# A count-matrix builder on one core: one-hot tables of two items interleaved by column, and the store engine's table reads taken four cells at a time

### Which function is being tuned?

```python
edge_index = jnp.stack([src, dst])

def gin_conv(x, W, b, src, dst):                                   # layer 0, twice
    agg = jax.ops.segment_sum(x[src], dst, num_segments=N)
    return (x + agg) @ W + b

messages = x[src] + x[dst] + edge_attr                             # layer 1
out = jax.ops.segment_sum(messages, dst, num_segments=x.shape[0])

edge_input = jnp.concatenate([x[row], x[col], edge_attr, d_raw], axis=-1)   # layer 2
h = jax.nn.silu(edge_input @ ew1 + eb1)
m_ij = jax.nn.silu(h @ ew2 + eb2)
agg = jax.ops.segment_sum(m_ij, row, num_segments=x.shape[0])

msg = norm[:, None] * (xc @ W1.T + b1 + xr * xc @ W2.T + b2)       # layer 3
agg = jax.ops.segment_sum(msg, row, num_segments=n)

x = _layernorm(x + layer(x), axis=-1)                              # after each layer
```

### What does the change do?

`iota_b` and `iota_wide` hold each number twice, side by side. `shift` and a new tile `low` hold a batch's 8 numbers as 4 pairs. The one-hot tables are laid out as 4 pairs by columns by 2: the two items of a pair alternate from column to column. The compare therefore reads, for each column, the two adjacent numbers of a pair in place of one repeated number. `low` is a 16-bit copy, made by an instruction of its own; before, the upper half of the 32-bit number in `ends` was read in place. `hot_far` now waits for `shift` and `low` (`shifted` counts to 2 a turn). TensorE reads each item's table with a step of two elements, as weights and as moving data.

ACT loads `until`, `plane` and `cell` for 4 slots at once (`slots_row`), at slots 0 and 4 of a loop turn of 8.

```diff
+HALF = 4
-            nc.gpsimd.iota(k["iota_wide"][:], [[1, SUPER]], base=0, channel_multiplier=0,
+            nc.gpsimd.iota(k["iota_wide"][:], [[1, SUPER], [0, 2]], base=0, channel_multiplier=0,
...
-    k["iota_wide"] = ctx.enter_context(nc.sbuf_tensor("c_iota_wide", [P, SUPER], FP16))
+    k["iota_wide"] = ctx.enter_context(nc.sbuf_tensor("c_iota_wide", [P, SUPER, 2], FP16))
...
-        shift = [sb(f"shift{s}", [P, BATCH], FP16) for s in range(BATCHES)]
-        hot_far = [sb(f"hot_far{s}", [P, BATCH, P], BF16) for s in range(BATCHES)]
-        hot_near = [sb(f"hot_near{s}", [P, BATCH, SUPER], FP16) for s in range(BATCHES)]
+        shift = [sb(f"shift{s}", [P, BATCH // 2, 2], FP16) for s in range(BATCHES)]
+        low = [sb(f"low{s}", [P, BATCH // 2, 2], BF16) for s in range(BATCHES)]
+        hot_far = [sb(f"hot_far{s}", [P, BATCH // 2, P, 2], BF16) for s in range(BATCHES)]
+        hot_near = [sb(f"hot_near{s}", [P, BATCH // 2, SUPER, 2], FP16) for s in range(BATCHES)]
...
+        def slots_row(engine, name, it, s, low, top, why):
+            _, values = nc.values_load_multi_w_load_instructions(
+                rows[name][0:1, ds(it * RING + s, HALF)], engines=[engine], min_val=low, max_val=top,
+                skip_runtime_bounds_check_because=why)
+            return values
...
-                    dve.tensor_tensor(shift[s][:], ends[s][:, :, 1], base[:, at], ALU.subtract).then_inc(shifted[s], 1)
-
-
-                    low = ends[s][:].bitcast(BF16)[:, :, 1]
-                    dve.tensor_tensor(hot_far[s][:], bc(k["iota_b"][:], 1, BATCH), bc(low, 2, P),
+                    dve.tensor_tensor(shift[s][:].rearrange("p q e -> p (q e)"), ends[s][:, :, 1], base[:, at], ALU.subtract).then_inc(shifted[s], 1)
+
+                    dve.tensor_copy(low[s][:].rearrange("p q e -> p (q e)"), ends[s][:, :, 0]).then_inc(shifted[s], 1)
+                    dve.wait_ge(shifted[s], it * 2 + 2)
+                    dve.tensor_tensor(hot_far[s][:], bc(k["iota_b"][:], 1, BATCH // 2), bc(low[s][:], 2, P),
                                       ALU.is_equal).then_inc(hots_made[s], 1)
-                    dve.wait_ge(shifted[s], it + 1)
-                    dve.tensor_tensor(hot_near[s][:], bc(k["iota_wide"][:], 1, BATCH), bc(shift[s][:], 2, SUPER),
+                    dve.tensor_tensor(hot_near[s][:], bc(k["iota_wide"][:], 1, BATCH // 2), bc(shift[s][:], 2, SUPER),
                                       ALU.is_equal).then_inc(hots_made[s], 1)
...
-                            pe.matmul(p_ring[:, ds(banks[c], 1), :], hot_far[s][:, c], hot_near[s][:, c], start=False, stop=True,
+                            pe.matmul(p_ring[:, ds(banks[c], 1), :], hot_far[s][:, c // 2, :, c % 2], hot_near[s][:, c // 2, :, c % 2], start=False, stop=True,
...
-                    at = ds(it * RING + s, 1)
-                    until = nc.values_load(rows["until"][0:1, at], engines=[ACTIVATION], min_val=1, max_val=ITEMS,
-                                           skip_runtime_bounds_check_because="how many items end the slot")
-                    plane = nc.values_load(rows["plane"][0:1, at], engines=[ACTIVATION], min_val=0, max_val=PLANES - 1,
-                                           skip_runtime_bounds_check_because="a plane of the table")
-                    cell = nc.values_load(rows["cell"][0:1, at], engines=[ACTIVATION], min_val=0, max_val=NB - 1,
-                                          skip_runtime_bounds_check_because="a block of the plane")
-                    act.wait_ge(done, until)
+                    if s % HALF == 0:
+                        until = slots_row(ACTIVATION, "until", it, s, 1, ITEMS, "how many items end the slot")
+                        plane = slots_row(ACTIVATION, "plane", it, s, 0, PLANES - 1, "a plane of the table")
+                        cell = slots_row(ACTIVATION, "cell", it, s, 0, NB - 1, "a block of the plane")
+                    act.wait_ge(done, until[s % HALF])
```

More of the change, by code:

```diff
@@ L169, in _ @@
                            allow_small_or_imprecise_dtypes=True)
-            nc.gpsimd.iota(k["iota_b"][:], [[1, P]], base=0, channel_multiplier=0,
+            nc.gpsimd.iota(k["iota_b"][:], [[1, P], [0, 2]], base=0, channel_multiplier=0,
                            allow_small_or_imprecise_dtypes=True)
-            nc.gpsimd.iota(k["iota_wide"][:], [[1, SUPER]], base=0, channel_multiplier=0,
+            nc.gpsimd.iota(k["iota_wide"][:], [[1, SUPER], [0, 2]], base=0, channel_multiplier=0,
                            allow_small_or_imprecise_dtypes=True)
@@ L719, in alloc_constants @@
     k = {n: ctx.enter_context(nc.sbuf_tensor("c_" + n, s, F32)) for n, s in shapes.items()}
-    k["iota_b"] = ctx.enter_context(nc.sbuf_tensor("c_iota_b", [P, P], BF16))
-    k["iota_wide"] = ctx.enter_context(nc.sbuf_tensor("c_iota_wide", [P, SUPER], FP16))
+    k["iota_b"] = ctx.enter_context(nc.sbuf_tensor("c_iota_b", [P, P, 2], BF16))
+    k["iota_wide"] = ctx.enter_context(nc.sbuf_tensor("c_iota_wide", [P, SUPER, 2], FP16))
     for n, w in (("blk_out", CHUNKS), ("unsorted", 1), ("extra_far", P), ("extra_near", P)):
@@ L1046, in _ @@
                     act.mul(p_ring[:, s], p_ring[:, s], 0.0).then_inc(evicted, 1)
-                    act.dma_start(planes[:, ds(plane, 1), ds(cell, 1)], cells[s][:].unsqueeze(1).unsqueeze(1)).then_inc(stored[s], 16)
+                    act.dma_start(planes[:, ds(plane[s % HALF], 1), ds(cell[s % HALF], 1)], cells[s][:].unsqueeze(1).unsqueeze(1)).then_inc(stored[s], 16)
             for s in range(RING):
```

### What does the profiler show before the change?

One profiled execution on the slowest core, in us unless ns is written; L12 is line 12 of the kernel. 1 busy time (PEld: TensorE's weight loads), 2 busy tenths in 40 slices (PEclk: granted clock), 3 DMA queues, 4 the chain that ended last, 5 costly groups with the idle time before them and its releaser, 6 DMA issues. The chain is left out here.

```text
span 10852.7 us, 167129 instructions
## 1 busy us (share of the span) xinstructions
PE 6041.0 (56%) x43186; PEld 5018.0 (46%) x43187; DVE 5269.9 (49%) x9074; ACT 2228.0 (21%) x4530; POOL 3588.3 (33%) x3345
## 2 busy tenths in 40 slices
PE   0122333333331566665137767677888888788696
PEld 0122333333331311111037667577777777777496
DVE  6666333333331699999224454333333333333344
ACT  0465000000000244444420000111221111121132
POOL 0000777777777000000000000245555554555000
PEclk9999999999999856566568788798999998999697
DMA  0200222222222222222145557222222222222263
GB/s 21 101 0 8 41 40 40 40 40 40 40 40 26 41 52 52 52 52 52 52 165 220 227 219 273 64 75 77 78 77 78 78 78 75 77 79 79 40 222 118
DMA packets 1450866, 876.35 MB, mean 81 GB/s; under 512 B 905023, under 2 KB 1376596, under 8 KB 1425535
## 3 DMA queue, kind: packets, MB, share of 16 engines
q1 hardware_dynamic: 1237570, 639.77, 20.6%
q0 software_dynamic: 106048, 137.48, 6.0%
q10 hardware_dynamic: 107136, 97.57, 2.6%
HBM read 713.06 MB, written 159.27 MB: 80 GB/s over the span
## 5 line engine op out<-in xcount | busy, mean ns | idle before, releaser
L653 POOL DMA_INDIRECT out_records<-scatter_recs,scatter_rows x1650 | 1964.3, 1190 | 1194.4 <-issue 1193.8
L1567 POOL DMA_INDIRECT edge_mlp_b_rows<-b_table,edge_mlp_recs x1664 | 1613.7, 970 | 2045.3 <-DMA edge_mlp_recs<-out_records 1512.9
L712 PE MATMUL scatter_sum<-scatter_attr,scatter_hot 128*128 128x65 f32 x3328 | 810.3, 422 | 1508.0 <-DMA scatter_attr<-in_edge_attr 1244.0
L712 PEld LDWEIGHTS scatter_sum<-scatter_attr,scatter_hot 128*128 128x128 f32 x3328 | 741.0, 328 | 1577.4 <-DMA scatter_attr<-in_edge_attr 1164.5
L1027 PE MATMUL pairs_p_ring<-pairs_hot_near,pairs_hot_far 128*128 128x512 f16 x2256 | 958.2, 575 | 726.3 <-ACT pairs_p_ring L1046 630.3
L1010 DVE TENSOR_TENSOR pairs_hot_near<-c_iota_wide,pairs_shift 128x4096 f16<-128x4096 f16 x282 | 1245.3, 4416 | 0.0
L1682 DVE CAST edge_mlp_hot_t<-edge_mlp_p_hot 128x512 f32<-128x512 bf16 x416 | 287.8, 692 | 1746.5 <-DMA edge_counts<-pairs_cells 979.7
L1027 PEld LDWEIGHTS pairs_p_ring<-pairs_hot_near,pairs_hot_far 128*128 128x128 bf16 x2256 | 276.0, 122 | 1407.7 <-issue 1372.1
L1621 PE MATMUL edge_mlp_p_pre<-edge_mlp_hot_t,edge_mlp_a_blk 128*128 128x128 f32 x3328 | 755.0, 313 | 299.9 <-DVE edge_mlp_hot_t L1682 143.0
L760 DVE TENSOR_TENSOR nodes_wide_sums<-nodes_wide_sums,scatter_sum 128x65 f32 x1664 | 386.0, 232 | 1011.1 <-issue 868.5
L1104 POOL MEMSET sum_x_parts<- 128x192 bf16 x2 | 0.5, 260 | 2444.3 <-POOLq L123 2444.3
(11 more groups left out here) (419 smaller groups left out, 9269.9 us busy)
## 6 DMA issues: line engine op xcount, KB each, us to landing
sum_x_tiles<-edge_counts SPq DMA_DIRECT2D x78, 1536.0 KB, 7.4
edge_mlp_a_blk<-a_table SPq DMA_DIRECT2D x1664, 64.0 KB
edge_counts<-pairs_cells ACTq DMA_DIRECT2D x744, 128.0 KB, 1.7
sum_z_tiles<-edge_counts SPq DMA_DIRECT2D x48, 1920.0 KB, 7.8
sum_y_tiles<-edge_counts SPq DMA_DIRECT2D x39, 1536.0 KB, 7.6
scatter_attr<-in_edge_attr SPq DMA_DIRECT2D x1664, 32.0 KB
sum_x_tiles<-edge_counts SPq DMA_DIRECT2D x26, 1664.0 KB, 9.8
pairs_ends<-out_records SPq DMA_DIRECT2D x2256, 1.0 KB, 1.6
```

Source lines behind the costliest of these rows:

```text
L653: pool.indirect_dma_start(out=out_rec, out_offset=bass.IndirectOffsetOnAxis(ap=rows[s][:, c:c + 1], axis=0), in_=recs[s][:, c], in_offset= ...
L712: mm = pe.matmul(psum[s][:, c, 0:F + 1], hot[s][:, c], attr[s][:, c], start=True, stop=True)
L1567: pool.indirect_dma_start(out=b_rows[s][:, c], out_offset=None, in_=b_tab, in_offset=bass.IndirectOffsetOnAxis(ap=recs[s][:, c, FE + 1:FE ...
```

### How long did it take before?

| | us |
|---|---|
| runs of the kernel | 10843.75, 10837.68, 10864.26; median 10843.75 |
| profiled execution, device time | 10854.43 |
| its span, first to last instruction | 10852.7 |
| stage `count_pairs`, first item transfer to the last cell's copy | 3632 to 5564 |
| ... of it after the last product | 5285.5 to 5564 |

### Faster or slower?

The kernel now needs 2.9% less time.

| | before | after |
|---|---|---|
| median of the runs, us | 10854.01 (10837.68 to 10868.03, 4 runs) | 10532.70 (10524.86 to 10541.22, 4 runs) |
| ratio, 95% interval | | 0.9711, 0.9692 to 0.9729 |
| profiled execution, us | 10854.43 | 10525.61 |
| first item transfer to the start of the last clearing | 1931.1 | 1620.6 |

The change makes the kernel 2.9% faster: 321 us by the medians, to 10532.70 us where 10538 had been forecast. In the profiled executions 310 of the 329 us lie in `count_pairs`. The stages behind it took 5269 us instead of 5290. The change does not touch them, on the chips of the experiments they took 5195 to 5343, and no run ties the 21 us to the change.

What follows compares the result with a forecast made beforehand. ACT (5.80 us a batch) and DVE (5.55) share the bound, SP (5.08) close behind. Flow -213 and tail -92 make -305 us: 10854.4 becomes 10549, less 10.7 for the median: 10538 us, range 10465 to 10650.

Steps and rivals of the forecast that it cites:

- SP as the next bound: SP's item transfers: its own issuing, 1431.6 us or 5.08 us a batch, stays and its 195.7 us wait for DVE goes.
- low end of 4.85 us a batch: SP's issuing if unhindered: 24 transfers in 13.57 us plus one more load of 0.526, giving 1368 us in all.
- Rival 1: DVE's compares keep one number a cycle: DVE binds at 5.74 us a batch, total 10733 us; chance 0.06.
- The estimate by the Trainium skill: DVE's large compare: two results a cycle when all tensors are 16-bit with step 1, so 2.28 us.
- Rival 2: PE's products reading every second element are dear, up to 0.946 us each: total up to 11233 us; chance 0.07.
- ACT and the tail: ACT's copy slots fall from 2.57 to 1.71 us; the 109 after the last product take 186 us, a gain of 92.
- Rival 3: On ACT a load of four costs as four loads: 5.4 us a batch, tail gains only 17, total 10714; chance 0.04.
- The last product: PE's last product at 5072 instead of 5285.5: last transfer at 5063.7, then landing 1.6, DVE 3.2, eight products 3.6 us.
- The sum: Whole stage: -213 us to the last product and -92 in the tail, together -305 us.
- A sign that misled: Sign in the trace after: the prediction is wrong if PE idles less than before; no size given.
- DVE's waits: Sign in the trace after: DVE idles for its transfers, with DMA as releaser; no size given.

Runs made afterwards that it cites:

- one half alone: Only the one-hots as changed, ACT's loads as before, against the kernel before: ratio 1.0047; only the loads of four, one-hots as before: 0.9856.

### Why was the prediction right, step by step?

- **SP as the next bound** carried the sum, and held: SP's starts span 1430.5 us against 1431.6 forecast, with a wait of 3.1 us against "near nothing". Putting one transfer in moves the pace by 0.45 us, taking one out by 0.48. That SP is the cause, and does not merely keep step, is thereby shown from both sides. The low end of 4.85 us a batch does not follow from its sum as written: 13.57 us and one more load of 0.526 are 14.10 for three batches, 4.70 each. (Counted from the start of the first load, 3631.1, it is 4.85.) Nothing hung on it, as the pace came out at 5.078.
- **DVE.** The batch takes 3.17 us against 3.2; `hot_far` 0.69 against 0.71, `hot_near` 2.28 against 2.40. Rival 1 fell. I had taken 0.549 ns a number from a compare of another kind, with 32-bit numbers and one tensor operand; that it came so near is luck. That it is the interleaving that speeds up the compare is shown by the two halves: `hot_near` takes 2.28 us wherever the tables are interleaved, and 4.42 where they are not. The estimate by the Trainium skill ("VectorE: DVE Perf Modes", "What auto-detection actually checks") was 2.28 us, and the trace agrees with it. The two estimates differ by 0.12 us, and that difference stays under SP's cover.
- **PE.** Rival 2 fell. Eight products take 3.59 us with a step of two, the same as without. The rule in the Trainium skill ("Advanced Engine Details and Errata", "SBUF Cachelines"), by which two hits to a line suffice, would have it so. The prediction also allowed that the time of line 563 was mostly a fixed cost of small products. The trace of before speaks against that. Products of 128 contiguous 16-bit columns, more than line 563 has, go faster at the same granted clock of 1.00:

```profile
10318.82 1.00 PE L1222 MATMUL sum_z_p_t<-sum_z_ident,sum_z_tiles 128*128 128x128 f16 x15
```

  That is at most 0.067 us each, against 0.092 at line 563. Whether line 563 pays for its step of 330 bytes or for adding every product into the same place is not shown.
- **ACT and the tail.** Here a term was mis-sized. The tail was put at 186 us and took 173.5. Unloaded slots are 1.25 us apart, as taken (1.27); the loaded slot takes 2.56 instead of 2.83. I had priced a further number in a load at 0.035 us, from one number on ACT and eight on SP. The loads of four stand in the trace:

```profile
L981 ACTq TENSOR_LOAD <-pairs_row_until x186: 305/316/500, 3633.7 to 5249.5; - x186
L981 ACTq TENSOR_LOAD <-pairs_row_plane x186: 303/364/550, 3634.0 to 5249.9; - x186
L981 ACTq TENSOR_LOAD <-pairs_row_cell x186: 302/308/312, 3634.3 to 5250.4; - x186
```

  Their medians sum to 0.988 us, where three loads of one number came to 0.978: the nine further numbers cost 0.01 together, not 0.31. Rival 3, which had them cost as much as loads of their own, fell. The slot of 1.63 us in place of 1.71 makes some 9 of the 12.5 us; most of the rest is two slots fewer in the tail, 107 against 109.
- **The last product** came at 5082.3, not 5072. The transfers began 2.5 us later than before and ended at 5065.1 (forecast 5063.7). Then it took 17.2 us where I had added 8.4 for landing, DVE and eight products. Near the end SP no longer binds. Windows of the copies on ACT, first through most of the flow and then for its last part, and under them the same of the products on PE (PE and PEld):

```profile
3640.00:4980.00 1340.00, 339.39 (x580) 0.75 0.29 58
...
5030.00:5064.00 34.00, 11.98 (x22) 0.50 0.35 83
```

```profile
3640.00:4980.00 1340.00, 765.66 (x2112) 248.89 (x2112) 0.75 0.29 58
...
5030.00:5064.00 34.00, 15.07 (x32) 3.99 (x32) 0.50 0.35 83
```

  For most of the flow 580 slots go with 2112 products, 2.2 to a batch of eight. In the last stretch it is 22 with 32, 5.5 to a batch, and ACT starts one every 1.55 us (34/22): there it is the bound, and PE waits over 3 us for a clearing:

```profile
5055.99 1.89 PE L1034 MATMUL pairs_p_ring<-pairs_hot_near,pairs_hot_far 128*128 128x512 f16 x4 [3.22 <-ACT pairs_p_ring L1050]
5058.61 1.88 PE L1034 MATMUL pairs_p_ring<-pairs_hot_near,pairs_hot_far 128*128 128x512 f16 x4 [0.73 <-ACT pairs_p_ring L1050]
5064.01 1.89 PE L1034 MATMUL pairs_p_ring<-pairs_hot_near,pairs_hot_far 128*128 128x512 f16 x4 [3.52 <-ACT pairs_p_ring L1050]
```

  The backlog is worked off after the last transfer. I had treated the mean of 2.26 slots a batch as the flow; the last cells hold fewer items each. The two slots that the tail has fewer were done before the last product.
- **The sum.** The forecast had -213 us for the flow and -92 for the tail; measured were -203 and -105. The two misses, of 10 and 13 us, nearly cancel, so -305 for the stage against -308 says less than it seems. That the median came within 5 us of 10538 is luck. For the profiled execution the sum gave 10549 us, and it took 10525.61: 21 of these 24 us lie in the later stages, outside the prediction. Against these stand the 10.7 us that the forecast subtracted to get from the profiled execution to the median (they came from three runs; with the fourth they are 0.4) and the 7 us by which the median of after lies above its own profiled execution.
- **A sign that misled.** "I am wrong if PE idles less than before": it does, 658.2 us against 726.3, and the mechanism held all the same. The stretch to the last product lost 203 us and PE's busy time only 137, so the idle time had to fall; as a share of the stretch it went from 42% to 43%. The forecast itself shortened the stretch by 213 us and left PE's busy time as it was, so the sign contradicted it.
- **DVE's waits** were to have the transfers as releaser, and the trace puts 288 of 552 us down to PE. These are waits for transfers under the wrong name. The rows of DVE and PE above show one: the shift at 4309.02 waits 2.11 us "for PE". But DVE waits there for products of three batches earlier, and even those of two batches earlier, the eight at 4302.34, were over at 4305.93. Over the trace of after, the last landing of a batch came later than the end of those products in 275 of the 281 batches that waited, with 520 of 542 us of the waits, and DVE started a median of 0.23 us after that landing (the first batch is left out). With three transfers on GpSimd it is the other way round: in 140 of 149 waiting batches the products came last, so the 203 us of waits that the trace puts down to PE there are real.

### What carries over to other kernels?

Where two engines stand close above a third, price the edits together and the third engine before either: here one half alone was worth next to nothing, the other 220 us, both 352. Where one wait is for two things, look up when each of them was done before believing the name that the trace gives. A queue that only starts transfers shows no busy time; its bound is the time from first to last start less its waits. Take its cost apart into what is paid for each transfer and what once for each batch, before estimating what moving a transfer saves.

### What did the runs show of the hardware?

- Starts of transfers with a fresh address from a register are 0.526 us apart on SP, with the address of the one before 0.427. On GpSimd, 0.592 us apart; I had expected 0.95 to 1.49 from its indirect ones.
- A register load of one number takes 0.28 to 0.42 us on ACT, of four 0.31 to 0.36, of eight 0.55 to 0.72 (run with loads of eight); of eight on SP it takes 0.52 (all medians). From one to four numbers costs nearly nothing, from four to eight 0.18 to 0.40 us.
- The granted clock over the flow was 0.60 before, 0.75 after and 0.87 with three transfers on GpSimd, while PE's busy share was 58, 57 and 63%. The same 2256 products took 958, 821 and 697 us. No term of the prediction held that; while SP was the bound it changed nothing that the runs show.
